# Score products and second products issued for two attention units at a time

## What was changed

The latent unit goes from second to third in its tile. The scores of local units 0 and 1 are issued together at the tile's first step, those of 2 and 3 together at its fourth, side by side in columns 0 to 127 and 128 to 255 of banks 0 to 3. The second products of a pair are issued together at the step of its second unit. The turned probabilities `pt1` have four buffers instead of two. The tail of a tile comes one step later.

```diff
-            pt1 = [xts0[:, j, :] for j in range(2)]
+            pt1 = [xts0[:, j, :] for j in range(2)] + [sa(f"pt{j}", [P, SW])[:] for j in (2, 3)]
-            LAST = (NT - 1) * UN + 10
+            LAST = (NT - 1) * UN + 11
+            FIRST, SECOND = (0, 3), (1, 4)
-                return k // UN, (0, -1, 1, 2, 3)[k % UN]
+                return k // UN, (0, 1, -1, 2, 3)[k % UN]
...
# TensorE
-                            if k:
+                            if k and k % UN not in SECOND:
                                 pe.wait_ge(m["s_rd"], 2 * k)
...
-                            else:
-                                g2, o = u // 2, u % 2
-                                for w_ in range(2):
-                                    c0 = P * i + W * w_
-                                    for j in range(4):
-                                        last_ = T.matmul(bank[j][W * w_:W * w_ + W, 0:P], qt[32 * j:32 * j + 32, b, o, g2, c0:c0 + W],
-                                                         kt[32 * j:32 * j + 32, b, g2, c0:c0 + P], start=True, stop=True)
-                                last_.then_inc(m["s_ps"], 1)
+                            elif k % UN in FIRST:
+                                g2 = u // 2
+                                for o in range(2):
+                                    for w_ in range(2):
+                                        c0 = P * i + W * w_
+                                        for j in range(4):
+                                            last_ = T.matmul(bank[j][W * w_:W * w_ + W, P * o:P * o + P], qt[32 * j:32 * j + 32, b, o, g2, c0:c0 + W],
+                                                             kt[32 * j:32 * j + 32, b, g2, c0:c0 + P], start=True, stop=True)
+                                last_.then_inc(m["s_ps"], 2)
...
-                        if 0 <= n < NT * UN:
+                        if 0 <= n < NT * UN and n % UN not in FIRST:
...
-                                g2, o = u // 2, u % 2
-                                for w_, v_ in enumerate((vs, v3)):
-                                    for j in range(4):
-                                        last_ = T.matmul(bank[6][32 * j:32 * j + 32, P * g2 + W * w_:P * g2 + W * w_ + W],
-                                                         v_[:, i, 4 * g2 + j, o:o + 2, :].rearrange("p c d -> p (c d)"),
-                                                         pt1[n % 2][:, P * j + W * w_:P * j + W * w_ + W], start=(o == 0 and w_ == 0), stop=(o == 1 and w_ == 1))
-                            last_.then_inc(m["pv"], 1)
+                                g2 = u // 2
+                                for o in range(2):
+                                    for w_, v_ in enumerate((vs, v3)):
+                                        for j in range(4):
+                                            last_ = T.matmul(bank[6][32 * j:32 * j + 32, P * g2 + W * w_:P * g2 + W * w_ + W],
+                                                             v_[:, i, 4 * g2 + j, o:o + 2, :].rearrange("p c d -> p (c d)"),
+                                                             pt1[(n - 1 + o) % 4][:, P * j + W * w_:P * j + W * w_ + W],
+                                                             start=(o == 0 and w_ == 0), stop=(o == 1 and w_ == 1))
+                            last_.then_inc(m["pv"], 1 if u < 0 else 2)
...
# VectorE
-                            v.wait_ge(m["s_ps"], k + 1)
+                            v.wait_ge(m["s_ps"], k + 2 if k % UN in FIRST else k + 1)
-                                    ins = V.tensor_tensor_reduce(sub[k % 2][:, c, :], bank[c][:, 0:P], mask[:, 0 if t == 0 else 1, :],
+                                    ins = V.tensor_tensor_reduce(sub[k % 2][:, c, :], bank[c][:, P * (u % 2):P * (u % 2) + P], mask[:, 0 if t == 0 else 1, :],
...
# ScalarE
-                            await_(a, m["pv"], it, 2 * NU, n - 1)
+                            if n > 3:
+                                a.wait_ge(m["pv"], n - 3)
-                            A.copy(pt1[n % 2][:, 0:nc_], bank[4][:, 0:nc_]).then_inc(m["pt_a"], 1)
+                            A.copy(pt1[n % 4][:, 0:nc_], bank[4][:, 0:nc_]).then_inc(m["pt_a"], 1)
...
```

More of the change, by code:

```diff
@@ L632, in step @@
                             T.matmul(bank[7][:, 256:256 + R * NT], ones[:], oh[:].rearrange("p e t -> p (e t)"), start=True, stop=True).then_inc(m["rt_pre"], 1)
-                        t = tail(k, 7)
+                        t = tail(k, 8)
                         if t is not None:
@@ L637, in step @@
                             T.matmul(bank[7][:, 0:D], remt[:], rw[:], start=True, stop=True).then_inc(m["rem_ps"], 1)
-                        t = tail(k, 8)
+                        t = tail(k, 9)
                         if t is not None:
@@ L643, in step @@
                             last_.then_inc(m["yt_ps"], 1)
-                        t = tail(k, 9)
+                        t = tail(k, 10)
                         if t is not None:
@@ L677, in step @@
                                     for c in range(4):
-                                        last_ = T.matmul(bank[7][32 * c:32 * c + 32, 0:P], gvp[:, c, :], pt1[n % 2][:, P * c:P * c + P],
+                                        last_ = T.matmul(bank[7][32 * c:32 * c + 32, 0:P], gvp[:, c, :], pt1[n % 4][:, P * c:P * c + P],
                                                          start=True, stop=True)
@@ L681, in step @@
                                     for c in range(2):
-                                        last_ = T.matmul(bank[7][64 * c:64 * c + 64, 0:P], gvh[:, c, :], pt1[n % 2][:, P * c:P * c + P],
+                                        last_ = T.matmul(bank[7][64 * c:64 * c + 64, 0:P], gvh[:, c, :], pt1[n % 4][:, P * c:P * c + P],
                                                          start=True, stop=True)
                             else:
-                                if u == 0:
+                                if u == 1:
                                     if t:
@@ L888, in step @@
                         s_ = k // NU
-                        t = tail(k, 10)
+                        t = tail(k, 11)
                         if t is not None:
@@ L1010, in step @@
                         if 0 <= n < NT * UN:
-                            await_(a, m["pv"], it, 2 * NU, n - 1)
+                            if n > 3:
+                                a.wait_ge(m["pv"], n - 3)
                             a.wait_ge(m["pt_ps"], at(it, 2 * NU, n + 1))
                             nc_ = GH * seen(unit(n)[0]) if unit(n)[1] < 0 else 4 * P
-                            A.copy(pt1[n % 2][:, 0:nc_], bank[4][:, 0:nc_]).then_inc(m["pt_a"], 1)
-                        t = tail(k, 6)
+                            A.copy(pt1[n % 4][:, 0:nc_], bank[4][:, 0:nc_]).then_inc(m["pt_a"], 1)
+                        t = tail(k, 7)
                         if t is not None:
-                            a.wait_ge(m["pv"], UN * t + 2)
+                            a.wait_ge(m["pv"], UN * t + 3)
                             if t:
```

## The program it belongs to

```python
# x: (1, 4096, 256), layer-normed; W = 64, blocks of 64 queries see 128 keys
sc = einsum('bhnid,bhnjd->bhnij', Qb, Kw) / sqrt(16)
p = softmax(where(mask, sc, -inf))
local = einsum('bhnij,bhnjd->bhnid', p, Vw)
lsc = einsum('bhsd,bhnd->bhsn', GQ, GK) / sqrt(16)        # 8 latent heads, 64 latents
rem = einsum('bhsn,bhnd->bhsd', softmax(where(lmask, lsc, -inf)), GV) @ r_out_w
gl, gr = sigmoid(Q . gate_local_w), sigmoid(Q . gate_remote_w)
out = (gl * local + gr * rem) @ w_out
```

## Where the time went without the edit

| what | value |
|---|---|
| time, median of 3 runs | 1126.91 us (1125.61 to 1133.13) |
| the profiled execution, its own time | 1131.32 us |
| its span in the profile | 1129.5 us |
| mean granted TensorE clock | 0.982 |
| TensorE matmul busy | 1054.8 us (93%) |
| TensorE weight load busy | 865.6 us (77%) |
| VectorE busy | 595.5 us (53%) |
| ScalarE busy | 547.8 us (48%) |
| GpSimd busy | 439.9 us (39%) |

### Its profile

The page is one execution under the profiler, slowest core; times in us unless marked ns, Lnnn a source line. Parts: engine busy times, 40 slices in busy tenths (PEclk is TensorE's granted clock), DMA queues, the critical chain, the costliest instruction groups (busy, mean ns, idle before and its releaser), DMA issues. The chain is left out here.

```text
span 1129.5 us, 27904 instructions
## 1 busy us (share of the span) xinstructions
PE 1054.8 (93%) x9640; PEld 865.6 (77%) x9641; DVE 595.5 (53%) x2182; ACT 547.8 (48%) x1751; POOL 439.9 (39%) x385
## 2 busy tenths in 40 slices
PE   4987998999999899789999999999998999999998
PEld 4965666666666665468888888888886888888887
DVE  6658777666676767723333333333332444544444
ACT  3445988889898889622222222222222223333222
POOL 8022888445454446835246161724601111011110
PEclk9988999999999999889999999999998999999999
DMA  8453333101010003133040404223001110111110
GB/s 261 149 192 126 112 116 114 23 10 30 2 31 9 23 17 100 39 141 140 28 140 28 141 27 142 99 68 139 28 15 47 57 54 27 35 54 56 56 37 19
DMA packets 53612, 82.76 MB, mean 73 GB/s; under 512 B 6032, under 2 KB 43024, under 8 KB 53264
## 3 DMA queue, kind: packets, MB, share of 16 engines
q1 hardware_dynamic: 39696, 43.80, 12.6%
q0 software_dynamic: 9600, 33.56, 8.6%
q10 hardware_dynamic: 4224, 4.19, 1.1%
HBM read 48.51 MB, written 26.74 MB: 67 GB/s over the span
## 5 line engine op out<-in xcount | busy, mean ns | idle before, releaser
L1196 PE MATMUL bank<-weights,fxh 128*128 x608 | 168.3, 399 | 1.3 <-DVE fxl L1248 1.2
L1352 PE MATMUL bank<-exh,weights 128*128 128x512 f32 x512 | 158.9, 392 | 2.9 <-PEq L1084 2.9
L922 DVE CUSTOM_DVE_ANT_0 wraw<-bank,mask 128x128 f32<-128x128 f32 x512 | 118.1, 286 | 49.6 <-PE bank L615 39.7
L1196 PEld LDWEIGHTS bank<-weights,fxh 128*128 128x128 f32 x608 | 112.7, 190 | 23.3 <-issue 1.8
L1334 POOL DMA_INDIRECT gat<-yg_rows,slot x32 | 30.4, 950 | 244.0 <-DVE acc L1414 202.7
L1253 DVE TENSOR_TENSOR hs<-sl,bank 128x512 f32<-128x512 f32 x76 | 52.3, 688 | 137.4 <-ACT sl L1120 137.3
L1120 ACT ACTIVATE sl<-bank 128x512 f32<-128x512 f32 x76 | 45.5, 599 | 147.1 <-PE bank L1196 147.1
L1215 PE MATMUL bank<-weights,hth 128*128 x608 | 113.6, 288 | 2.2 <-DVE htl L1260 2.2
L1014 ACT COPY xts<-bank 128x512 f32<-128x512 f32 (+1 forms) x160 | 89.8, 561 | 52.4 <-PE bank L626 50.8
L1352 PEld LDWEIGHTS bank<-exh,weights 128*128 128x128 f32 x512 | 96.3, 189 | 22.8 <-issue 3.0
L432 POOL TENSOR_TENSOR wraw<-wraw,fs 128x512 f32<-128x512 f32 (+1 forms) x80 | 80.1, 1001 | 85.4 <-DVE fs L944 68.3
(11 more groups left out here) (230 smaller groups left out, 2331.9 us busy)
## 6 DMA issues: line engine op xcount, KB each, us to landing
st<-in_w_t POOLq DMA_DIRECT2D x21, 1024.0 KB, 7.9
vs<-v SPq DMA_DIRECT2D x64, 96.0 KB, 2.3
xg_rows<-zrow SPq DMA_DIRECT2D x1, 4864.0 KB, 17.8
xin<-xg_rows SPq DMA_DIRECT2D x38, 128.0 KB, 2.1
yg_rows<-ysb SPq DMA_DIRECT2D x38, 128.0 KB, 1.7
acc<-in_x SPq DMA_DIRECT2D x8, 512.0 KB, 5.2
xn_rows<-xn_t ACTq DMA_DIRECT2D x8, 512.0 KB, 3.8
xn_cols<-xnt SPq DMA_DIRECT2D x1, 4096.0 KB, 11.9
```

The costliest lines, as they stand in the source:

```text
L922: ins = V.tensor_tensor_reduce(sub[k % 2][:, c, :], bank[c][:, 0:P], mask[:, 0 if t == 0 else 1, :], -HD ** -0.5, 3.0e38, ALU.add, ALU.min ...
L1196: last_ = T.matmul(bank[2 * q + ab][:], st_[:, k, :], wt[:, bass.ds(par, 1), k, ab, 512 * q:512 * q + 512].rearrange("p o f -> p (o f)"), ...
L1352: last_ = T.matmul(bank[2 * (c % 2) + ab][:], wt[:, B0, k, ab, P * c:P * c + P], xs[:, k, :], start=(n == 0), stop=(n == 3 * KD - 1))
```

## On the chip

Change in run time: -0.33%.

The changed kernel takes 1126.33 us, median of 20 runs (1124.33 to 1128.54). The kernel before, run beside it, takes 1130.95 us (1124.91 to 1133.83). The ratio is 0.9967, 95% interval 0.9954 to 0.998: 0.3% faster, where 1113 us had been forecast from a median of 1126.91 us in the first three runs of the kernel before. The runs of the kernel before are spread wider than those of the changed one; the lowest times of the two lie 0.6 us apart.

What follows compares the result with a forecast made beforehand. TensorE was taken to bound the attention; of 0.76 us a tile saved, 0.55 us over about 26 tiles is 14 us, less about 1 us for the drain, giving 1113 us, range 1097 to 1131.

Steps and rivals of the forecast that it cites:

- Where the limit lies: Attention pass, about 141 to 508 us: TensorE sets the pace, busy 79.40 of the 85 us read at full clock.
- What the pairs save: Array-shape changes before transposes and second products: 2 x 0.17 + 2 x 0.21 = 0.76 us a tile, 24 us over 32 tiles.
- What is given back: Per attention tile, 0.1 to 0.2 us of the saving is lost again, leaving 0.55 us over about 26 tiles.
- The loss that the prediction named: TensorE's wait for VectorE's latent subtraction, about 0.5 us a tile, loses the second products that stood beside it.
- ScalarE's small reserve: ScalarE idles only 9.9 us in 85, about 1.3 us a tile; its copies now wait behind a double set of scores.
- The drain after the last tile: End of the attention: the drain gains one step, about 1 us less gain.
- The last tiles bring little: From 424 us TensorE already waits more, its clock 0.88 there, so little of the saving comes through.
- The way to a slower time: Pairs starve scores-to-VectorE-to-ScalarE chain; 0.57 us beside each latent unit becomes waiting, 18 us more, 1145 us; slower by over 1%: 0.15.

## Review

### Why the prediction was wrong

The change is nearly a draw because TensorE spends most of what it saves in work on waiting for other engines. In the middle of the attention a tile takes 12.22 us instead of 12.32: TensorE is busy for 10.91 us of it instead of 11.42, and idle for 1.31 us instead of 0.90 (tile time from the trace, times TensorE's busy share from 169 to 424 us). The two halves of the change nearly cancel. With the second products in pairs, the latent unit third and the tail a step later, but single scores, the kernel took 1139.07 us, 1.1% above the kernel before. Pairing the scores as well brought it to 1126.33 us, 12.7 us back. What the first half costs is waiting: with it alone a tile took 12.64 us, its work fell to 11.19 us, but its idle time rose to 1.45 us.

- *Where the limit lies: TensorE sets the pace.* Right for the kernel before: with about 0.8 us of second products added a tile (busy 11.42 to 12.25 us) it took 19.4 us more. The changed kernel, with the same work added, took 12.6 us more, so less of TensorE's time seems to count once it is made faster.
- *What the pairs save: 0.76 us a tile, from halving the gaps before second products and before transposes.* The measured fall of TensorE's busy time is 0.51 us a tile (11.42 to 10.91), so this term was too large: 0.23 us came with the second products and their new order (11.42 to 11.19), where 0.42 had been counted, and 0.28 us with the pairs of scores (11.19 to 10.91), where 0.34 had been counted. The gaps before second products did halve (7.2 to 3.8 us in 85 us). The gap before the transposes did not (6.5 to 6.1 us in 85 us): they come five times a tile in either kernel. What the pairs of scores save lies in the matmuls, which had been held to stay as they are: 32 in a row are busy for 0.70 us, 16 for 0.48 us. And a pair of scores that no longer follows second products starts 0.37 us after a projection, where scores behind second products had started 0.09 us after them. The Trainium skill, page "TensorEngine Tiling (Array Packing)", section "Key Properties", says that a change of tiling mode drains TensorE. The 0.37 us in this trace agree with it; the 0.09 us, from one narrow shape to another, show that such a change can cost much less.
- *What is given back: "I give back 0.1 to 0.2 us a tile".* This is the step that failed. Idle time rose by 0.41 us a tile (0.90 to 1.31), so 0.10 us of the 0.51 stayed, where 0.55 us had been forecast. The loss that the prediction named did come, and was not priced too low: from the latent scores to the next local ones it takes 2.67 us whatever TensorE does, second products that lay inside this turn moved to another step, and at one bare latent step TensorE stands 1.21 us instead of 0.85 us. But fewer latent steps are bare, and this wait grew only from 9.9 to 11.4 us in 255 us, 0.07 us a tile. The waits that the prediction put at nothing are the larger part: the output projection waits 4.5 us in 255 us for VectorE's sum, 0.22 us a tile, where it had waited less than 0.5 us; the scores wait 2.2 us more for VectorE's reads of local units, and the transposes 1.1 us more for ScalarE's copy. That the wait of the output projection costs time on its own was not tried. The latent wait does cost time: moving two projections by one step, so that one of the bare steps holds one, brought 5.5 us, and this wait fell from 11.4 to 6.5 us.
- *ScalarE's small reserve, 9.9 us in 85.* It was named as a limit and is a minor one: with ScalarE 25 us lighter in 255 us, the changed kernel gained 3.5 us and the kernel before none. (At 12.32 us a tile the reserve is 1.4 us a tile, not 1.3.)
- *The drain after the last tile: about 1 us.* In the traces it was 2.5 us: from the start of the last copy of turned probabilities to the start of the last sum it takes 4.2 us before and 6.8 us after. Part of that is the clock. The granted clock was 0.73 in the first of these stretches and 0.53 in the second, which is almost all at the lower level, 1.2 GHz, after four tiles in which TensorE had been busy 75% of the time. In the changed kernel with the projections moved, where TensorE had been as busy and the last tiles run the same program, the clock stayed at 1.00 and the drain took 4.6 us.
- *The last tiles bring little.* Taken with the drain, this held. The last four tiles, with no projections left, took 3.6 us less (48.6 to 45.0 us between the first and the last copy of their turned probabilities), of which the drain took back 2.5 us. The granted clock in these tiles was 0.88 before and 0.96 after, so that not all of the 3.6 us need come from the change. The whole attention ended 3.1 us earlier.
- *The way to a slower time, a chain starved by pairs, 1145 us.* This did not come: the wait beside the latent unit grew by 0.07 us a tile, not by 0.57.

What stays open: the latent unit third and the tail a step later, with nothing in pairs, were not run by themselves, so their part and that of the paired second products are not told apart. Whether the kernel before gains as much from moved projections was not run either. Nor was a latent unit with PSUM banks of its own tried, as all eight banks are in use. Columns of its own in shared banks are ruled out by what the Trainium skill, page "PSUM — Partial Sum Buffer", section "PSUM bank collisions raise a hardware error", says: two engines may not be in the same 32 partitions of one bank at once, even at other addresses. No run here shows it.

### What to carry to other kernels

Work that lies inside another engine's round trip can cost nothing: in this kernel the latent turn takes 2.67 us with second products inside it and 2.66 us without. Before regrouping such work for efficiency, look where the engine will have to stand afterwards, at the regrouped work and at every other handoff: most of the new waiting here came at places that the forecast had not priced. Price a regrouping by the busiest engine's busy and idle time a tile, both: here busy fell 0.51 us and idle rose 0.41 us. Add the same small load to the old and the new kernel: how much of it shows in the time is an estimate of how much of a saving can.

### What was not expected

The kernel with the least TensorE work was among the slowest: with the second products directly behind the scores TensorE was busy 10.61 us a tile and the kernel took 1149.79 us, against 11.42 us and about 1130 us before. And a wait's row can name the wrong engine: with the scores in pairs and the second products single, a load of second products held for 1.27 us was put down to a copy that had ended 0.96 us earlier, while VectorE's `mixt` ended 0.07 us before it.
